# Attention over values of 32-row examples: one masked 128-row product per head, or four 32-row products in four row groups and four PSUM banks

### What is the reference?

```python
q, k, v = (qkv[:, :, 0], qkv[:, :, 1], qkv[:, :, 2])        # qkv = x1 @ qkv_w + qkv_b
attn = jax.nn.softmax(jnp.einsum('bthd,bshd->bhts', q, k) * scale, axis=-1)
attn_out = jnp.einsum('bhts,bshd->bthd', attn, v).reshape(Bc, Tc, INNER)
attn_out = attn_out @ out_w + out_b
```

### What was edited?

Each head and group becomes four products, one per example: weights of 32 rows by 128 columns, 32 columns streamed. The four use different row groups of TensorE and write to four banks, one bank per example position, which hold all four heads of the quad. All four banks are taken before the first product. The copies go by bank and no longer add the bias of v; its product with the output weights is worked out once and added to the output bias. The second layer's values move behind `attend`, VectorE makes all four low parts ahead of the second layer's softmax, and the next lot's first head is projected ahead of the last output projection.

```diff
             def attend(s, q):
                 pe.wait_ge(probT_ready.sem, probT_ready.at(s, q + 1))
                 ring1.wait_emptied(pe, s, "v", G * q + G - 1)
+                banks = [begin(ring1, s, "o", GB * q + b) for b in range(GB)]
                 for h in range(QUAD):
-                    ps = begin(ring1, s, "o", QUAD * q + h)
                     for g in range(G):
-                        last = mm(ps[:, g * P:(g + 1) * P], v_tok[:, g, h * DH1:(h + 1) * DH1], probT[:, g * QUAD + h, :], start=True, stop=True)
-                    last.then_inc(ring1.filled_sem, 1)
+                        for b in range(GB):
+                            own, at_col = slice(b * T, (b + 1) * T), (h * G + g) * T
+                            last = mm(banks[b][:, at_col:at_col + T], v_tok[own, g, h * DH1:(h + 1) * DH1], probT[own, g * QUAD + h, own], start=True, stop=True)
+                            if h == QUAD - 1 and g == G - 1:
+                                last.then_inc(ring1.filled_sem, 1)
...
                     if second:
                         turn2(r, q)
-                        values2(r, q)
                     attend(s, q)
                     if second:
+                        values2(r, q)
                         scores2(r, q)
...
-                project_out(s, QUADS - 1)
                 q_and_k_next(s, 0)
+                project_out(s, QUADS - 1)
                 to_tokens(ring1, s, "y", yT, yT_ready, s, 0)
...
                     if second:
                         widen(r, q)
-                        lower_outputs(s, q, (0, 1))
+                        lower_outputs(s, q)
                         shifted(ring_of(r), r, q, 1, prob2, two)
-                        lower_outputs(s, q, (2, 3))
...
+            dve.wait_ge(bias_summed.sem, 1)
+            for c in range(C):
+                dve.tensor_tensor(column("out_b", c), column("out_b", c), y_bank[c][:, 0:1], ALU.add).then_inc(out_b_ready.sem, 1)
```

More of the change, by code:

```diff
@@ L139, in first_fills @@
             fills += qk(q + 1, range(QUAD))
-        fills += [("o", QUAD * q + h, "dve") for h in range(QUAD)]
+        fills += [("o", GB * q + b, "dve") for b in range(GB)]
         if q < QUADS - 1:
@@ L432, in build @@
         out_in = sem("out_in", 16 * QUADS)
-        o_high_ready, h_high_ready, h_ready2 = sem("o_high_ready", H), sem("h_high_ready", 2 * HALF), sem("h_ready2", 2 * HALF)
+        o_high_ready, h_high_ready, h_ready2 = sem("o_high_ready", QUADS * GB), sem("h_high_ready", 2 * HALF), sem("h_ready2", 2 * HALF)
         f2_used, xm2_high_ready, xm2_ready = sem("f2_used", HALF), sem("xm2_high_ready", C), sem("xm2_ready", C)
@@ L456, in build @@
         zeroed = sem("zeroed")
+        bias_summed, out_b_ready = sem("bias_summed"), sem("out_b_ready")
         drive_ready, consts3, shift_ready = sem("drive_ready", C), sem("consts3"), sem("shift_ready")
@@ L816, in _ @@
             gru_hidden(1, T - 1)
+            pe.wait_ge(plain_in[2].sem, 16 * 3)
+            pe.wait_ge(z_ready.sem, z_ready.at(T - 1, 2))
+            for c in range(C):
+                for h in range(H):
+                    at = h * D + c * P
+                    last = mm(y_bank[c][:, 0:1], plain[0][:, at:at + P], column("qkv_b", 2 * H + h), start=(h == 0), stop=(h == H - 1))
+            last.then_inc(bias_summed.sem, 1)
             pe.wait_ge(lot_w_in.sem, 16)
@@ L898, in attend @@
                 ring1.wait_emptied(pe, s, "v", G * q + G - 1)
+                banks = [begin(ring1, s, "o", GB * q + b) for b in range(GB)]
                 for h in range(QUAD):
-                    ps = begin(ring1, s, "o", QUAD * q + h)
                     for g in range(G):
-                        last = mm(ps[:, g * P:(g + 1) * P], v_tok[:, g, h * DH1:(h + 1) * DH1], probT[:, g * QUAD + h, :], start=True, stop=True)
-                    last.then_inc(ring1.filled_sem, 1)
+                        for b in range(GB):
[3 more added lines that the diff above has]
+                                last.then_inc(ring1.filled_sem, 1)
             def project_out(s, q, heads=range(QUAD)):
                 pe.wait_ge(out_in.sem, out_in.at(s, 16 * (q + 1)))
+                if s == 0 and q == 0:
+                    pe.wait_ge(out_b_ready.sem, C)
+                ring1.wait_emptied(pe, s, "o", GB * q + GB - 1)
                 for h in heads:
-                    ring1.wait_emptied(pe, s, "o", QUAD * q + h)
                     for c in range(C):
@@ L1089, in lot @@
                         values(s, q + 1)
+                q_and_k_next(s, 0)
                 project_out(s, QUADS - 1)
-                q_and_k_next(s, 0)
                 to_tokens(ring1, s, "y", yT, yT_ready, s, 0)
@@ L1273, in outputs @@
                     act.wait_ge(oT_used.sem, oT_used.at(s, q))
-                for h in range(QUAD * q, QUAD * q + QUAD):
-                    ps = ring1.wait_filled(act, s, "o", h)
-                    act.activation(split[:, h % QUAD, 0, :], ps[:, :], ACT.Identity, bias=column("qkv_b", 2 * H + h)).then_inc(o_high_ready.sem, 1)
+                for b in range(GB):
+                    ps = ring1.wait_filled(act, s, "o", GB * q + b)
+                    dst = split[:, 0:QUAD, 0, :].rearrange("p h (g b t) -> p h g b t", g=G, b=GB)[:, :, :, b, :]
+                    act.activation(dst, ps[:, :].rearrange("p (h g t) -> p h g t", h=QUAD, g=G), ACT.Copy).then_inc(o_high_ready.sem, 1)
             def project2(r):
@@ L1336, in lot @@
                         q_and_k(s, q + 1)
+                    outputs(s, q)
                     if second:
                         values2(r, q)
-                    outputs(s, q)
-                    if second:
                         exps(prob2, (ring_of(r).emptied_sem["dve"], ring_of(r).emptied(r, "s", q)), exp2_ready, DH2)
@@ L1548, in modulate_split, with of_block, lower_outputs @@
                     dve.tensor_tensor(xm2_low[:, c, :], xm[:, c, :], xm2_high[:, c, :].bitcast(F32), ALU.subtract).then_inc(xm2_ready.sem, 1)
[L1550 to L1554, removed]
+            def of_block(part, b):
+                return split[:, 0:QUAD, part, :].rearrange("p h (g b t) -> p h g b t", g=G, b=GB)[:, :, :, b, :]
+            def lower_outputs(s, q):
+                for b in range(GB):
+                    dve.wait_ge(o_high_ready.sem, o_high_ready.at(s, GB * q + b + 1))
+                    dve.tensor_tensor(of_block(1, b), ring1.bank(s, "o", GB * q + b)[:, :].rearrange("p (h g t) -> p h g t", h=QUAD, g=G),
+                                      of_block(0, b).bitcast(F32), ALU.subtract).then_inc(ring1.emptied_sem["dve"], 1)
             def lower_hidden(s, m):
@@ L1695, in lot @@
                         widen(r, q)
-                        lower_outputs(s, q, (0, 1))
+                        lower_outputs(s, q)
                         shifted(ring_of(r), r, q, 1, prob2, two)
-                        lower_outputs(s, q, (2, 3))
                         def last_turned2(q=q):
-                            ring1.wait_filled(dve, s, "o", QUAD * q + QUAD - 1)
+                            ring1.wait_filled(dve, s, "o", GB * q + GB - 1)
                         shares(r, q, 1, prob2, exp2_ready, probT2_ready, two, last_turned2)
                     else:
-                        lower_outputs(s, q, range(QUAD))
+                        lower_outputs(s, q)
                 gate(s, 0, "out_b", GATE1)
@@ L1721, in lot @@
                 assert not second or two.k == CHAIN2, two.k
+            dve.wait_ge(bias_summed.sem, 1)
+            for c in range(C):
+                dve.tensor_tensor(column("out_b", c), column("out_b", c), y_bank[c][:, 0:1], ALU.add).then_inc(out_b_ready.sem, 1)
+            dve.wait_ge(out_b_ready.sem, C)
             one.start(0)
```

### Where does the old version spend its time?

One profiled execution on the slowest core, in us unless ns is written; L12 is line 12 of the kernel. 1 busy time (PEld: TensorE's weight loads), 2 busy tenths in 40 slices (PEclk: granted clock), 3 DMA queues, 4 the chain that ended last, 5 costly groups with the idle time before them and its releaser, 6 DMA issues.

```text
span 1877.3 us, 36848 instructions
## 1 busy us (share of the span) xinstructions
PE 1760.3 (94%) x15111; PEld 1470.7 (78%) x15111; DVE 1190.5 (63%) x2671; ACT 846.9 (45%) x1852; POOL 386.2 (21%) x276
## 2 busy tenths in 40 slices
PE   6999799899999999999999999999999975799998
PEld 6999688778777777887787788778778852599998
DVE  4444334466846666774667577575856656688887
ACT  2355454344345434444543443454344321377776
POOL 0145300040004003100400220040013004133333
PEclk9999799999999999999999999999999996799999
DMA  7138544243342324333332333243243200000000
GB/s 293 50 151 322 220 158 169 79 174 119 113 158 106 142 77 171 132 117 120 128 135 90 150 143 113 93 177 133 71 157 135 91 9 1 1 19 18 18 21 21
DMA packets 43583, 215.71 MB, mean 115 GB/s; under 512 B 4300, under 2 KB 12200, under 8 KB 22440
## 3 DMA queue, kind: packets, MB, share of 16 engines
q1 hardware_dynamic: 43432, 213.58, 30.9%
HBM read 188.01 MB, written 25.56 MB: 114 GB/s over the span
## 4 chain that ended last, share of the span: by engine, by line
PE 68%; DVE 12%; issue 9%; POOL 5%; ACT 4%; DMA 1%; SPq 0%; POOLq 0%; ACTq 0%; DVEq 0%
PE bank L853 25%; PE bank L919 14%; PE bank L902 6%; PE bank L804 5%; PE bank L794 5%; DVE arena L1581 4%; POOL arena L730 2%; PE bank L996 2%; PE bank L943 2%; PE bank L893 2%; PE bank L843 2%; PE bank L1021 1%; PE bank L988 1%; PE bank L1012 1%; PE bank L832 1%
## 5 line engine op out<-in xcount | busy, mean ns | idle before, releaser
L853 PE MATMUL bank<-xm_high,w_ring 128*128 128x512 f32 x1024 | 338.2, 401 | 6.4 <-DVE xm_low L1608 4.0
L1213 ACT ACTIVATE arena<-bank,col 128x512 f32<-128x512 f32 x256 | 173.9, 689 | 306.9 <-PE bank L853 306.8
L853 PEld LDWEIGHTS bank<-xm_high,w_ring 128*128 128x128 f32 x1024 | 194.4, 190 | 52.9 <-ACT arena L1213 5.4
L678 POOL TENSOR_TENSOR rstd<-spread,minus_half 128x4 f32<-128x4 f32 x24 | 24.3, 1012 | 948.7 <-DVE spread L1517 750.8
L853 PE MATMUL bank<-xm_low,w_ring 128*128 128x512 f32 x512 | 201.3, 393 | 0.0
L678 POOL TENSOR_TENSOR rstd<-ss,minus_half 128x32 f32<-128x32 f32 x32 | 172.8, 5429 | 110.9 <-DVE ss L1614 110.9
L919 PE MATMUL bank<-split,w_out 128*128 128x512 f32 x768 | 190.1, 398 | 0.0
L1581 DVE STREAM_TRANSPOSE arena<-arena 32x512 f32<-32x512 f32 x256 | 179.9, 703 | 5.4 <-PE bank L1012 0.6
L919 PEld LDWEIGHTS bank<-split,w_out 128*128 128x128 f32 x768 | 140.0, 188 | 36.5 <-issue 7.8
L853 PE MATMUL bank<-w_ring,xm_high 128*128 128x512 f32 x512 | 161.4, 396 | 0.0
L1213 ACT ACTIVATE arena<-bank 128x512 f32<-128x512 f32 x176 | 103.7, 594 | 123.3 <-PE bank L853 78.1
(11 more groups left out here) (153 smaller groups left out, 3193.6 us busy)
## 6 DMA issues: line engine op xcount, KB each, us to landing
w_ring<-w_parts SPq DMA_DIRECT2D x128, 1024.0 KB, 5.9
w_out<-w_parts SPq DMA_DIRECT2D x32, 1024.0 KB, 4.8
w_parts<-split SPq DMA_DIRECT2D x40, 512.0 KB, 3.4
arena<-in_L_cond_qkv_w SPq DMA_DIRECT2D x12, 512.0 KB, 9.4
arena<-in_x SPq DMA_DIRECT2D x4, 1024.0 KB, 8.4
out_x<-arena SPq DMA_DIRECT2D x32, 128.0 KB, 1.7
arena<-in_L_cond_out_w SPq DMA_DIRECT2D x1, 2048.0 KB, 9.4
arena<-in_L_cond_ffn_w SPq DMA_DIRECT2D x4, 512.0 KB, 7.2
```

The source lines that it names most:

```text
L678: pool.tensor_tensor(dst, src, minus_half[:, 0:n], ALU.pow).then_inc(dst_ready.sem, 1)
L853: last = mm(ps[:, :], narrow(c, n), wide(c, w), start=((c, n, w) == (0, 0, 0)), stop=((c, n, w) == last_pass))
L1213: act.activation(dst, ps[:, 0:width], func, **kw).then_inc(ring.emptied_sem["act"], 1)
```

### How fast was the old version?

| engine or line | what the page says |
|---|---|
| TensorE matmul (PE) | busy 1760.3 us, 94% of the span |
| TensorE weight load (PEld) | busy 1470.7 us, 78% |
| VectorE (DVE) | busy 1190.5 us, 63% |
| ScalarE (ACT) | busy 846.9 us, 45% |
| chain that ended last | PE 68%, DVE 12%, issue 9% |
| L902, attention over values | 6% of that chain, 1024 matmuls, busy 119.6 us |
| L1277, ScalarE copy of an output bank | 128 times, 687 ns each |
| L1553, VectorE low part of an output bank | 128 times, 743 ns each |

### What was expected?

It took TensorE as the chain through most of a lot, with weight loads pricing attention over values; +14 us there, +9 for banks, +8 at the gate and under 3 for bias gave about +33, 1912 us, range 1842 to 1985.

### Did it help?

Change in run time: +5.9%.

The changed kernel takes 1990.42 us (1987.23 to 1995.17, 4 runs) against 1880.14 us for the kernel before in the same runs: a ratio of 1.0589, with a 95% interval of 1.057 to 1.0607. It is slower by 110 us, past the end of the predicted range of 1842 to 1985 us. The profiled span is 1989.1 us.

What follows compares the result with a forecast made beforehand.

Steps and rivals of the forecast that it cites:

- its sum: Whole kernel: +14 us for attention over values, +9 for banks, +8 at the gate, bias under 3; about +33 us.
- The price of the stage at full clock: Attention over values: weight loads limit it, 3.3 to 4.9 us a quad, about 4.0; +0.4 us in 32 quads, +14 us.
- the 1.23 us of the scores: Nearest row for attention over values: 128 pairs with 32-column weights; four times as wide gives up to 4.9 us.
- The prediction's rival: Attention over values: 32-row loads cost about half or hide better, some 2 us, about 1848 us; chance of faster 0.33.
- The bank wait: Before attention over values: four free banks wait for the last key copy, about +0.4 us in 24 quads, +9 us.
- The wait at the gate: After the output projection: the turn to tokens needs the 1.41 us gate, about +1 us in 8 lots, +8 us.
- The bias: Product of v's bias with the output weights, worked out once: under 3 us.

### Why was the prediction wrong?

The direction was right (slower, 61% chance), the size was not: 1912 us forecast, 1990 us measured. Of the 110 us about 50 are loss of clock, for which the prediction had no term; 36 are the new order, the waits and the bias product, for which it had about 20; the other 25 come with the row-group products even at full clock, where it had 14.

**Main cause: the row-group products (weights of 32 rows, 32 columns streamed, four side by side) let TensorE's clock fall to 1.2 GHz, and the steps behind them pay for it.** In an ordinary quad the granted clock was 1.00 ahead of attention over values, 0.84 in it and 0.50 in the 3.87 us of the second layer's values and scores, which take 1.97 us at full clock behind 128-row products. This happened in 25 of 32 quads. With the 128-row products put back and all else of the change kept, the kernel took 1914.7 us and the clock fell in no quad. With the row-group products kept but streaming 128 columns each instead of 32 (three of each quad's four heads are then left out of the output), it took 1939.9 us, and again the clock fell in no quad. So the loss of clock is worth about 50 us (ratios of 1.0589 and 1.0329 to the kernel before, a difference of 0.026 of 1879 us), nearly half of the 110. What separates the two is the columns streamed, and with them the columns written. From the first scores to the last feed-forward layer the traces of the two differ by 52 us: 10 us lie in attention over values itself (3.6 us of it idle time marked as issue), 17 in the second layer's values, 13 in its scores and 14 in the projections; all other stages together are 2 us shorter. The step of the prediction that failed is its sum, which lacks this term as a whole: it priced every stage from rows of the kernel before, where the lots ran at 0.99 of the clock, without asking what a stage with far less streaming would do to the clock.

**The price of the stage at full clock.** The prediction took weight loads for the limit and estimated 3.3 to 4.9 us a quad, 4.0 in the middle, for 3.57 us before. The limit was right and the middle too high: 3.70 us, which is 32 loads of 0.116 us in each of four row groups that load side by side. Weights of 32 columns instead of 128 brought the stage to 1.20 us, while four times the streamed columns made it 3.78 us. So the change cut what was nearly free, the streaming, and left the number of columns loaded in each row group as it was. The 0.10 us that the trace of the kernel before showed for one load led near it, with 3.3 us; the 1.23 us of the scores, whose weights have 32 columns, scaled by four to 4.9 us, did not.

The Trainium skill, page "TensorE: Matmul & The Clock Gate", section "LDWEIGHTS (loading the stationary operand)", says that "A 32×128 weight load takes the same time as a 128×128 weight load". This case's trace agrees: 0.116 us for a load and product of 32 rows in a row group, against 0.114 us (3.66 us for 32 instructions) for one of 128 rows before; the recorded loads themselves have a median of 187 against 192 ns.

**The side that would have been faster.** The prediction's rival supposed that a load of 32 rows costs half as much or hides better, so that the stage falls to some 2 us. It does neither: the stage got to 1.20 us only with fewer columns loaded, not with fewer rows.

**The waits.** The prediction had about 9 us for the free banks, 8 us at the gate and under 3 us for the bias, 20 us in all. With all of the change but the row-group products the kernel took 36 us more than before. The bank wait was near, somewhat low: the turn ahead of the stage went from 12.7 to 25.1 us in the lots, 12.4 us more. The wait at the gate was put too high: the output projections with it gained 5.4 us. The bias was far too low: in the changed kernel its 32 products of one streamed column, 64 instructions, stand on the path for 12.3 us, behind the GRU and ahead of the first lot.

The chain of waits of the changed kernel there, L825 being the bias product, and the granted clock in that stretch, as a whole and in its two parts:

```profile
206.06 0.14 issue
206.20 12.30 PE bank L825 x64
```

```profile
206.30:218.40 12.10, 12.10 (x65) 12.10 (x65) 1.10 (x5) 3.57 (x6) 3.20 (x3) 0.56 0.67 257
206.30:207.80 1.50, 1.50 (x15) 1.50 (x15) 1.10 (x5) 1.49 (x4) 0.24 (x1) 1.00 1.00 399
207.90:218.40 10.50, 10.50 (x51) 10.50 (x51) 0.00 (x0) 2.08 (x2) 2.86 (x3) 0.50 0.61 234
```

Each instruction loads 128 columns of weights and takes about 0.10 us while the clock is 1.00 and 0.21 us once it is 0.50, 0.19 us on average. So the clock is missing from this price too: 64 instructions at 0.10 us would be 6.4 us, an estimate from these rows. Some 4 to 5 us of the product ran beside work that had been on the path anyway: with the 128-row products put back, the first scores start 7.6 us later than before. The rest of the 36 us is spread: 3.7 us in attention over values, which gains in the first lot, where the next values wait for the low part of a bank; 4.6 us in the projections and 2.6 us in the second layer's values.

**What stays open.** Row-group products at full clock, streaming 128 columns, still took 25 us more than 128-row products. Their traces, of one execution each, differ by 20 us, and 10.5 us of that are in the stage itself: 0.14 us in each of the 28 quads after the first lot, which is 4 us, and longer stays in the first lot and two other quads, one of them with 2.6 us of idle behind the last product that the trace marks as issue. Some 10 us lie in small pieces in other stages (the second layer's scores 3.6 us, its values 2.8 us, its output projection 2.3 us); the last 5 us are not in these two traces, and no run took any of it apart. What let the clock fall in the bias product no run tests either: TensorE had idled for 0.81 us ahead of it.

### What carries over to other kernels?

When a product is cut into row groups, count the columns loaded as weights in each group, not the columns streamed: with float32 weights of 128 columns and 32 columns streamed, four groups side by side took 3.70 us for the work that 16 full products, two instructions each, did in 3.57 us. Look also at the granted clock behind the new stage and at unchanged steps there: between the traces with and without the fall of the clock, 10 us lay in the stage that caused it and 44 us in steps behind it. Zeros that ride along in a dense product can be nearly free, where they stream under weight loads that are needed anyway: with four times the streamed columns the row-group stage went from 3.70 to 3.78 us.

### What did the runs show of the hardware that was not expected?

- The granted clock fell from 1.00 to 0.50 while TensorE was busy without a gap (4.32 of 4.32 us). What it did before the fall was row-group instructions of 32 rows, 128 to the stage, that streamed 32 columns each. Where the same instructions streamed 128 columns it stayed at 1.00.
- In the bias product, one streamed column to each load of 128 columns, the clock fell to 0.50 after some 1.5 us and stayed there while TensorE was busy for 10.50 of 10.50 us. So being busy did not bring it back there.
- The Trainium skill, page "TensorE: Matmul & The Clock Gate", section "HAM oscillation — how this bites in real kernels", ties such falls inside a kernel to idle gaps of TensorE. In the stretch of 4.32 us there was no gap, and 0.43 us of idle time ahead of it, with which 128-row products kept the clock at 1.00: it can fall without a gap that accounts for it, and the measurement decides.
- Weight loads in four row groups do run side by side: 128 loads of 128 columns in 3.70 us are 0.029 us each, against the 0.10 us of each instruction of the bias product at full clock, with a load into the whole array, and the 0.10 us that lay between two such loads in the kernel before.
